# Eight head pairs written out, and the values five steps behind the scores instead of four

## The chip, the cores and the metric

The kernel runs on 1 core of one Trainium2 chip. The metric is the device time of the kernel in microseconds. Three runs of the kernel before gave 1167.05, 1167.48 and 1169.2 us, so its median is 1167.48 us.

## What is computed

One layer: attention with 16 heads over a latent of 64 channels, then a gated feed-forward part, each between layer norms and with a residual. The input is 2048 tokens by 256 channels in fp32. Cut to what matters here:

```python
q = (x @ wq.T).reshape(B, S, N_HEADS, QK_HEAD)           # 16 heads, 128 + 64 channels
q_lat = jnp.einsum('bshd,hdc->bshc', q_nope, wkv_b_h[:, :NOPE])
scores = (jnp.einsum('bshc,btc->bsht', q_lat, kv_cache) + jnp.einsum('bshr,btr->bsht', q_pe, k_pe)) * SCALE
scores = jnp.where(causal[None, :, None, :], scores, NEG_INF)
attn = jax.nn.softmax(scores, axis=-1)
out_lat = jnp.einsum('bsht,btc->bshc', attn, kv_cache)
out = jnp.einsum('bshc,hdc->bshd', out_lat, wkv_b_h[:, NOPE:])
return out.reshape(B, S, N_HEADS * VDIM) @ wo.T
```

## The kernel before

The kernel has three stages: a setup (layer norm, keys, values, first queries), the attention over 8 pairs of heads, and the output projection with the feed-forward part. The change is in the attention and at its two ends.

**Units and steps.** In each pair of heads the 16 query tiles of 128 tokens are taken as 8 units, a small tile j together with the big tile 15 - j. So each unit has 17 blocks of 128 x 128 scores per head, whatever j is. `plan_attention` cuts a unit into six steps, three per head: the first half of the big tile, the small tile, the second half of the big tile. A step has 1 to 8 blocks. A pair has 48 steps, the attention 384. In what follows k is a step of a pair (0 to 47).

**What one step goes through.** TensorE (PE) writes the scores of step k + 2 into one of three PSUM slots (`score`, three fp32r matmuls per four blocks, L724 to L729). VectorE takes the negative maximum (`maxima`, L1296), ScalarE the exponential (`exponentials`, L1036) and its fp16 high part (`high_probs`, L985), VectorE the low part (`low_probs`, L1303). SyncE then issues one DMA transpose of both parts into `probT` (`turn`, L326), and TensorE multiplies them by the values (`add_values`, L750 to L752, three matmuls per block). `add_values` of a step runs LAG = 4 iterations after the iteration of the same number. `prob16` and `probT` are rings of 34 blocks, which is just one unit; `turn` waits until the values of the last step that used its place are done, and `high_probs` until that step's transpose has landed.

**Side work.** Each unit needs queries. `project` (L638 to L640) computes them for unit j + 2, ScalarE copies them, GpSimd rotates a part (`rope_group`), `turn_query` (L704) transposes them on TensorE, ScalarE rounds them to `q_hi` (`high_queries`, L985), and VectorE takes `q_lo` (`low_queries`, L1289). The first score of a new unit, issued in the iteration with k % 6 == 4, waits for that `q_lo` (semaphore `q_lo_ok`). `turn_out` transposes finished outputs; `absorb`, `turn_wo` and `value_map` prepare head weights once a pair. The table `side` in `plan_attention` says in which iteration each is issued: every engine walks the same list, so a row of the table moves the work on all of them. All of it shares one PSUM bank, and the list `reader` makes TensorE wait until the last content is copied out. On each engine the side work of an iteration stands behind the step work of that iteration: on VectorE behind `maxima(k + 2)` and `low_probs(k)`.

```python
                        if nk % 6 == 0:
                            pe.wait_ge(s["q_lo_ok"], ...)
                        pe.wait_ge(s["exped"], p * STEPS + max(k, 1))
                        score(nk)
```

**The loop.** TensorE, ScalarE, VectorE and GpSimd run the pairs as a hardware loop of 4 turns over 2 pairs; SyncE's program has all 8 pairs written out. The loop's body is the same in each turn, so the first and the last turn do work that nobody needs: at the start VectorE fills `prob16` (L1186), six transposes (L315) and the values of four steps that do not exist run on it; at the end TensorE computes the scores of two steps, two projections, one set of queries and one `absorb` beyond the last pair, with the work behind them on the other engines. The first operation of the next stage, `high_out` on ScalarE, waits for GpSimd's `roped` of the last of these projections.

## Time and profile before

| What | Value |
|---|---|
| median of 3 runs | 1167.48 us |
| the profiled execution, its own time | 1169.36 us |
| its span, first to last instruction | 1167.6 us |
| mean granted TensorE clock | 0.977 |
| PE busy | 1046.6 us (90%) |
| DVE busy | 899.2 us (77%) |
| ACT busy | 791.4 us (68%) |
| POOL busy | 568.6 us (49%) |
| DMA queue q1, share of 16 engines | 80.3% |

The span is 1.8 us shorter than the execution's own time, since that includes what lies around the instructions. Setup takes the first 70 us, the attention the stretch from about 70 to 971 us, the rest the last 196 us. The 8 pairs begin (with the score of their step 2) at 70.65, 181.19, 294.46, 405.35, 522.08, 634.50, 747.51 and 858.89 us.

### The profile page before, as it was taken

To read this page: it belongs to the slowest core of one execution; us is meant where nothing else is said; L and a number is where in the kernel's file an instruction comes from. 1 tells how busy PE (TensorE), PEld (TensorE's weight loads), DVE (VectorE), ACT (ScalarE), POOL (GpSimd) and SP (SyncE) were. 2 spreads that over 40 slices of the span, in tenths; PEclk is the share of its full clock that TensorE was granted. 3 is DMA by queue.
4 is the path that set the end of the run, shared out by engine and by line. 5 is a ranking of instruction groups with operands and counts; after the bars stand their busy time and mean duration, and the time that the engine had idled before them with its cause. 6 is when DMAs were issued, how large, how long until landed. Compare 5 with 4: busy or idle time off the path is not lost.

```text
span 1167.6 us, 30622 instructions
## 1 busy us (share of the span) xinstructions
PE 1046.6 (90%) x11217; PEld 865.9 (74%) x11217; DVE 899.2 (77%) x1418; ACT 791.4 (68%) x1230; POOL 568.6 (49%) x996
## 2 busy tenths in 40 slices
PE   3678998999899989988999899889998997799996
PEld 2566887888678867867787788768876886677875
DVE  6667988788688877867888798778886985676674
ACT  1257887787678877867788788778886884433331
POOL 3443555455345544644464455445653552455532
PEclk9889999999999999999999999999999998999998
DMA  7039999999899989997999999999999997001100
GB/s 175 12 72 171 178 165 152 190 180 161 141 182 180 162 161 168 175 148 146 175 177 161 165 180 180 141 168 178 177 158 162 173 168 169 19 1 36 36 10 28
DMA packets 603816, 162.93 MB, mean 140 GB/s; under 512 B 590096, under 2 KB 603408, under 8 KB 603664
## 3 DMA queue, kind: packets, MB, share of 16 engines
q1 hardware_dynamic: 603664, 160.92, 80.3%
q8 instruction: 93, 1.52, 0.5%
q14 instruction: 59, 0.48, 0.1%
HBM read 13.93 MB, written 2.10 MB: 14 GB/s over the span
## 4 chain that ended last, share of the span: by engine, by line
PE 55%; DVE 16%; DMA 13%; issue 10%; POOL 3%; ACT 2%; SPq 1%; ACTq 0%; POOLq 0%; DVEq 0%
DMA probT<-prob 13%; PE scores L724 8%; PE scores L728 8%; PE scores L729 7%; DVE prob L1303 5%; PE latent L750 4%; DVE negmax L1296 4%; PE latent L752 3%; PE latent L751 3%; PE scores L638 3%; PE shared L638 2%; PE shared L639 2%; PE shared L640 2%; PE scores L639 2%; PE scores L640 2%
## 5 line engine op out<-in xcount | busy, mean ns | idle before, releaser
L1296 DVE TENSOR_REDUCE negmax<-scores 128x1 f32<-128x640 f32 (+7 forms) x386 | 349.1, 905 | 166.4 <-PE scores L729 164.4
L1303 DVE TENSOR_TENSOR prob<-prob 128x640 f16<-128x640 f32 (+7 forms) x384 | 363.1, 946 | 0.0
L1036 ACT ACTIVATE prob<-scores,negmax 128x640 f32<-128x640 f32 (+7 forms) x385 | 331.0, 860 | 7.3 <-DVE negmax L1296 5.8
L985 ACT ACTIVATE prob<-prob 128x640 f16<-128x640 f32 (+7 forms) x384 | 309.2, 805 | 15.8 <-issue 4.2
L724 PE MATMUL scores<-kT_hi,q_hi 128*128 128x512 f32 (+2 forms) x691 | 281.5, 407 | 18.2 <-issue 8.4
L750 PE MATMUL latent<-v_hi,probT 128*128 128x65 f16 x2197 | 247.5, 197 | 45.6 <-DMA probT<-prob 45.3
L750 PEld LDWEIGHTS latent<-v_hi,probT 128*128 128x128 f16 x2197 | 199.7, 97 | 100.4 <-DMA probT<-prob 62.1
L728 PE MATMUL scores<-kT_lo,q_hi 128*128 128x512 f32 (+2 forms) x691 | 270.0, 391 | 0.0
L729 PE MATMUL scores<-kT_hi,q_lo 128*128 128x512 f32 (+2 forms) x691 | 247.5, 358 | 0.0
L751 PE MATMUL latent<-v_lo,probT 128*128 128x64 f16 x2197 | 243.9, 193 | 0.0
L752 PE MATMUL latent<-v_hi,probT 128*128 128x65 f16 x2197 | 242.6, 193 | 0.0
L752 PEld LDWEIGHTS latent<-v_hi,probT 128*128 128x128 f16 x2197 | 206.2, 97 | 0.0
L751 PEld LDWEIGHTS latent<-v_lo,probT 128*128 128x128 f16 x2197 | 205.9, 100 | 0.0
L473 POOL TENSOR_TENSOR wsum<-weight,raw_out 128x4 f32<-128x4 f32 x65 | 32.7, 503 | 323.7 <-ACT weight L1052 323.7
L724 PEld LDWEIGHTS scores<-kT_hi,q_hi 128*128 128x128 f32 x691 | 132.2, 191 | 35.3 <-issue 15.0
L729 PEld LDWEIGHTS scores<-kT_hi,q_lo 128*128 128x128 f32 x691 | 132.6, 192 | 15.1
L728 PEld LDWEIGHTS scores<-kT_lo,q_hi 128*128 128x128 f32 x691 | 136.2, 197 | 6.1
L638 PE MATMUL shared<-w_hi,xT_hi 128*128 128x256 f32 x264 | 75.6, 287 | 1.4 <-DVE q_lo L1289 1.4
L479 POOL TENSOR_TENSOR norm_out<-raw_out,inverse 128x128 f32<-128x128 f32 x65 | 26.2, 403 | 103.5 <-DVE inverse L1310 103.5
L639 PE MATMUL shared<-w_lo,xT_hi 128*128 128x256 f32 x264 | 75.3, 285 | 0.0
L640 PE MATMUL shared<-w_hi,xT_lo 128*128 128x256 f32 x264 | 75.0, 284 | 0.0
L985 ACT ACTIVATE qn<-shared 128x512 f32<-128x512 f32 x66 | 39.4, 598 | 50.3 <-PE shared L640 50.0
(193 smaller groups left out, 1887.6 us busy)
## 6 DMA issues: line engine op xcount, KB each, us to landing
probT<-prob SPq DMA_TRANSPOSE x390, 4.3
wqn<-L_attn_wq SPq DMA_DIRECT2D x9, 256.0 KB, 3.5
out_T<-L_attn_x SPq DMA_DIRECT2D x4, 512.0 KB, 4.1
wo_sb<-L_attn_wo SPq DMA_DIRECT2D x16, 128.0 KB, 3.0
x_res<-L_attn_x SPq DMA_DIRECT2D x4, 512.0 KB, 3.5
out<-result SPq DMA_DIRECT2D x8, 256.0 KB, 2.1
wqr<-L_attn_wq SPq DMA_DIRECT2D x18, 64.0 KB, 3.0
w_int<-L_ffn_wq_down SPq DMA_DIRECT2D x2, 352.0 KB, 3.7
```

The lines of the kernel that those rows point to most:

```text
L638: pe.matmul(dst, w_h, x_h, start=start, stop=False)
L639: pe.matmul(dst, w_h, x_l, start=False, stop=False)
L724: pe.matmul(dst, qh, kh, start=True, stop=False)
L728: pe.matmul(dst, qh, kl, start=False, stop=False)
L729: return pe.matmul(dst, ql, kh, start=False, stop=True)
L750: pe.matmul(latent[:, c0:c0 + C + 1], probT[:, hi + n], v_hi[:, b, :], start=n == 0, stop=False)
L751: pe.matmul(latent[:, c0:c0 + C], probT[:, hi + n], v_lo[:, b, :], start=False, stop=False)
L752: m = pe.matmul(latent[:, c0:c0 + C + 1], probT[:, lo + n], v_hi[:, b, :], start=False, stop=n == nb - 1)
L985: return act.activation(dst, src, ACT.Copy, **kw)
L1036: act.activation(prob[:, k % PROB_SLOTS, 0:w], scores[:, k % SCORE_SLOTS, 0:w], ACT.Exp, bias=negmax[:, r, part:part + 1]).then_inc(s["exp ...
L1296: dve.tensor_reduce(negmax[:, st["unit"] % 2, st["part"]:st["part"] + 1], scores[:, k % SCORE_SLOTS, 0:st["nb"] * P], AX.X, ALU.max, negat ...
L1303: dve.tensor_tensor(split_of(k, 1), prob[:, k % PROB_SLOTS, 0:w], split_of(k, 0), ALU.subtract)\
```

## The change

It writes the pair loop out on all four engines, with the waits on constants instead of registers. It leaves out the work at both ends that nobody needed, and with it the offsets in the semaphore counts. It sets LAG to 5, so `add_values` runs five iterations behind, with rings, score slots and probability slots as they were. In the side table `turn_out` goes from k % 6 = 0 to 1, `turn_query` from 2 to 3, `project` from 4 to 5 (it follows LAG), `absorb` from step 35 to 38, `turn_wo` from 41 to 40 and `value_map` from 45 to 44. The wait of each unit's first score for `q_lo` stays in the iteration with k % 6 = 4. `weigh` and `scale`, which finish a unit, follow LAG too. In the next stage the values of the last five steps (instead of four) are spread over the first rounds of `attend(0)`.

```diff
-LAG = 4
+LAG = 5
...
-        side[6 * j].append(("turn_out", j - 2))
+        side[6 * j + 1].append(("turn_out", j - 2))
         side[6 * j + LAG].append(("project", j + 2))
-        side[(6 * j + 8) % len(steps)].append(("turn_query", j + 2 - UNITS * ((6 * j + 8) // len(steps))))
-    side[6 * 5 + 5].append(("absorb", 0))
-    side[6 * 6 + 5].append(("turn_wo", 0))
-    side[6 * 7 + 3].append(("value_map", 0))
+        side[(6 * j + 9) % len(steps)].append(("turn_query", j + 2 - UNITS * ((6 * j + 9) // len(steps))))
+    side[6 * 6 + 2].append(("absorb", 0))
+    side[6 * 6 + 4].append(("turn_wo", 0))
+    side[6 * 7 + 2].append(("value_map", 0))
...
+    def sides(p, k):
+
+        return [(what, j) for what, j in side[k]
+                if (p < PAIRS - 1 or what != "absorb" and (what not in ("project", "turn_query") or j < UNITS))
+                and (p > 0 or j >= 0)]
...
-            sp.wait_ge(s["slots_full"], 1)
-            for k in range(-TURN_SEMS, 0):
...
-                sp.wait_ge(s["split_lo"], p * STEPS + k + 3)
+                sp.wait_ge(s["split_lo"], p * STEPS + k + 1)
 
-                last = max(steps[k]["users"])
-                if p * STEPS + last >= -LAG:
-                    sp.wait_ge(s["valued"], p * STEPS + last + LAG + 2)
+                last = p * STEPS + max(steps[k]["users"])
+                if last >= 0:
+                    sp.wait_ge(s["valued"], last + 1)
...
-            with pe.Fori(0, PAIRS // 2) as two:
-                for p in (two * 2, two * 2 + 1):
-                    reader = [("qn_ok", p * UNITS + 2)]
...
+            for p in range(PAIRS):
+                for k in range(STEPS):
+                    nk = (k + 2) % STEPS
+                    if p * STEPS + k + 2 < PAIRS * STEPS:
                         if nk % 6 == 0:
 
                             pe.wait_ge(s["q_lo_ok"], p * UNITS + steps[nk]["unit"] + 1 + UNITS * (k + 2 == STEPS))
-                        pe.wait_ge(s["exped"], p * STEPS + max(k, 1))
+                        if p * STEPS + k > 0:
+                            pe.wait_ge(s["exped"], p * STEPS + k)
                         score(nk)
...
-            act.wait_ge(s["roped"], PAIRS * UNITS + 2)
+            act.wait_ge(s["roped"], PAIRS * UNITS)
...
-            dve.memset(prob16[:, :], 1.0).then_inc(s["slots_full"], 1)
```

How the order of instructions moves, at three places.

First TensorE, around the transposes of a unit's queries (`shared<-ident,qn`). `v_hi,probT` are the values, `kT_hi,q_hi` the scores. Before:

```order
L727 MATMUL scores<-mask,ident 128x128
...
L750 MATMUL latent<-v_hi,probT 128x65 [waits turned4]
...
L704 MATMUL shared<-ident,qn 128x128 [waits roped,out_T_ok]
L704 MATMUL shared<-ident,qn 128x128 x3
L791 REGISTER_ALU
L724 MATMUL scores<-kT_hi,q_hi 128x512 [waits exped]
...
L750 MATMUL latent<-v_hi,probT 128x65 [waits turned5]
...
L791 REGISTER_ALU [waits q_lo_ok]
L724 MATMUL scores<-kT_hi,q_hi 128x512 [waits exped]
```

And now:

```order
L710 MATMUL scores<-mask,ident 128x128
...
L733 MATMUL latent<-v_hi,probT 128x65 [waits turned4]
...
L687 MATMUL shared<-ident,qn 128x128 [waits roped,out_T_ok]
L687 MATMUL shared<-ident,qn 128x128 x3
L707 MATMUL scores<-kT_hi,q_hi 128x512 [waits exped,q_lo_ok]
```

Before, one score and the values of one step stood between the transposes and the wait for `q_lo_ok`; now the wait is in the very next row.

Second VectorE, around `q_lo` of the same unit. `negmax` is `maxima`, `prob<-prob` is `low_probs`. Before:

```order
L1296 TENSOR_REDUCE negmax<-scores 128x1 [waits scored]
L1303 TENSOR_TENSOR prob<-prob 128x896 [waits split_hi]
L1288 REGISTER_ALU
L1289 TENSOR_TENSOR q_lo<-shared,q_hi 128x512 [waits q_hi_ok]
L1295 REGISTER_ALU
L1296 TENSOR_REDUCE negmax<-scores 128x1 [waits scored]
L1303 TENSOR_TENSOR prob<-prob 128x1024 [waits split_hi]
L1295 REGISTER_ALU [waits below_ok]
L1296 TENSOR_REDUCE negmax<-scores 128x1 [waits scored]
```

And now:

```order
L1287 TENSOR_TENSOR prob<-prob 128x896 [waits split_hi]
L1280 TENSOR_REDUCE negmax<-scores 128x1 [waits scored]
L1287 TENSOR_TENSOR prob<-prob 128x1024 [waits split_hi]
L1273 TENSOR_TENSOR q_lo<-shared,q_hi 128x512 [waits q_hi_ok]
L1280 TENSOR_REDUCE negmax<-scores 128x1 [waits scored,below_ok]
```

`q_lo` has moved behind one more maximum and one more low part; the maximum after it is that of the new unit's first score, which TensorE issues only after `q_lo`.

Third ScalarE, at the end of the last pair. Before:

```order
L985 ACTIVATE qn<-shared 128x512 [waits projected]
L985 ACTIVATE prob<-prob 128x512 [waits exped,turned5]
L1032 REGISTER_ALU
L1036 ACTIVATE prob<-scores,negmax 128x1024 [waits split_lo,maxed]
L1067 REGISTER_ALU
L1067 COMPARE_AND_BRANCH
L985 ACTIVATE o_hi<-out_T 128x512 [waits o_used,roped]
```

And now:

```order
L1019 ACTIVATE prob<-scores,negmax 128x512 [waits split_lo,maxed]
L968 ACTIVATE raw_out<-latent 128x390 [waits valued]
L1037 ACTIVATE weight<-below 128x4 [waits below_ok]
L968 ACTIVATE prob<-prob 128x512 [waits exped,turned5]
L968 ACTIVATE o_hi<-out_T 128x512 [waits o_used,roped]
```

The copy of a projection, the exponential beyond the last step and the loop's branch are gone; `o_hi` follows the last high part.

## Rows read from the trace of the kernel before

**Rows 1.** The page: busy time (1).

```profile
PE 1046.6 (90%) x11217; PEld 865.9 (74%) x11217; DVE 899.2 (77%) x1418; ACT 791.4 (68%) x1230; POOL 568.6 (49%) x996
```

**Rows 2.** Waits of PE over the span: us in total, times, longest us.

```profile
PE latent L750 <- DMA probT<-prob: 45.3, 41, 3.0
...
PE scores L724 <- issue: 8.4, 2, 4.7
PE scores L724 <- ACT prob L1036: 5.0, 5, 3.3
...
PE scores L724 <- DVE q_lo L1289: 1.3, 6, 0.2
```

**Rows 3.** Timeline of PE, pair 2, steps 20 to 22: start us, us, what, [idle before].

```profile
343.98 0.63 PE L704 MATMUL shared<-ident,qn 128*128 128x128 f32 x4
344.37 0.48 PE L724 MATMUL scores<-kT_hi,q_hi 128*128 128x512 f32 x1
...
345.52 0.28 PE L729 MATMUL scores<-kT_hi,q_lo 128*128 128x256 f32 x1
345.64 0.20 PE L750 MATMUL latent<-v_hi,probT 128*128 128x65 f16 x1
...
346.20 0.20 PE L750 MATMUL latent<-v_hi,probT 128*128 128x65 f16 x1
...
346.69 0.50 PE L724 MATMUL scores<-kT_hi,q_hi 128*128 128x512 f32 x1 [0.23 <-DVE q_lo L1289]
```

**Rows 4.** Timeline of DVE in the same stretch.

```profile
345.02 0.94 DVE L1303 TENSOR_TENSOR prob<-prob 128x768 f16<-128x768 f32 x1
345.88 0.68 DVE L1289 TENSOR_TENSOR q_lo<-shared,q_hi 128x512 fp32r<-128x512 f32 x1
346.49 0.94 DVE L1296 TENSOR_REDUCE negmax<-scores 128x1 f32<-128x768 f32 x1
```

**Rows 5.** DVE's instructions by shape: busy us, mean ns, idle before.

```profile
L1296 DVE TENSOR_REDUCE negmax<-scores 128x1 f32<-128x1024 f32 x65 | 79.3, 1220 | 63.4 <-PE scores L729 63.4
L1303 DVE TENSOR_TENSOR prob<-prob 128x1024 f16<-128x1024 f32 x64 | 79.1, 1236 | 0.0
...
L1303 DVE TENSOR_TENSOR prob<-prob 128x640 f16<-128x640 f32 x80 | 70.8, 885 | 0.0
...
L1296 DVE TENSOR_REDUCE negmax<-scores 128x1 f32<-128x512 f32 x32 | 21.8, 681 | 9.8 <-PE scores L729 9.8
```

**Rows 6.** Timeline of SyncE's queue, start of pair 2: first and last of 17 issues.

```profile
300.05 1.95 SPq L326 DMA_TRANSPOSE probT<-prob  x1
...
322.01 1.55 SPq L326 DMA_TRANSPOSE probT<-prob  x1
```

**Rows 7.** Timeline of PE where the loop turns from pair 1 to pair 2.

```profile
294.46 0.79 PE L724 MATMUL scores<-kT_hi,q_hi 128*128 128x512 f32 x1 [3.70 <-issue]
```

**Rows 8.** Windows (length, busy, PEclk, DMA): after a wait; sum of 7 at half clock.

```profile
109.20:116.00 6.80, 6.80 (x92) 5.91 (x93) 3.91 (x8) 5.09 (x8) 2.90 (x7) 1.00 1.13 228
...
sum 27.30, PE 24.86 PEld 19.86 DVE 7.41 ACT 6.01 POOL 4.64; mean PE 3.55 PEld 2.84 DVE 1.06 ACT 0.86 POOL 0.66
```

**Rows 9.** Timeline of PE: three waits for a transpose.

```profile
109.17 0.20 PE L750 MATMUL latent<-v_hi,probT 128*128 128x65 f16 x1 [1.64 <-DMA probT<-prob]
...
440.89 0.20 PE L750 MATMUL latent<-v_hi,probT 128*128 128x65 f16 x1 [1.88 <-DMA probT<-prob]
...
882.57 0.20 PE L750 MATMUL latent<-v_hi,probT 128*128 128x65 f16 x1 [2.55 <-DMA probT<-prob]
```

**Rows 10.** DVE's first instruction, and the first load of x (issued at 1.22 us).

```profile
3.10 7.31 DVE L1186 MEMSET prob<- 128x8704 f16 x1 [3.10 <-issue]
...
DMA to landing us min/median/max: 4.4/4.4/4.4
```

**Rows 11.** Timeline of ACT and PE, first work after the attention.

```profile
975.77 0.63 ACT L985 ACTIVATE o_hi<-out_T 128x512 fp32r<-128x512 f32 x1 [4.21 <-POOL qn L426]
...
977.27 0.77 PE L638 MATMUL scores<-o_hi,gmap_hi 128*128 128x512 f32 x1 [6.08 <-DVE o_lo L1468]
```

More of the change, by code:

```diff
@@ L741, in add_values @@
                 st = steps[k]
[L742 to L744 removed]
+                if k % 6 == 0 and p * UNITS + st["unit"] > 0:
+                    pe.wait_ge(s["raw_ok"], p * UNITS + st["unit"])
                 pe.wait_ge(s[f"turned{k % TURN_SEMS}"], turned_in(p, k))
@@ L780, in _ @@
             pe.wait_ge(s["k_lo_ok"], 4)
-            with pe.Fori(0, PAIRS // 2) as two:
-                for p in (two * 2, two * 2 + 1):
-                    reader = [("qn_ok", p * UNITS + 2)]
-                    for k in range(STEPS):
-                        nk = (k + 2) % STEPS
+            reader = [("qn_ok", 2)]
+            for p in range(PAIRS):
+                for k in range(STEPS):
+                    nk = (k + 2) % STEPS
+                    if p * STEPS + k + 2 < PAIRS * STEPS:
@@ L788, in _ @@
                         if nk % 6 == 0:
                             pe.wait_ge(s["q_lo_ok"], p * UNITS + steps[nk]["unit"] + 1 + UNITS * (k + 2 == STEPS))
-                        pe.wait_ge(s["exped"], p * STEPS + max(k, 1))
+                        if p * STEPS + k > 0:
+                            pe.wait_ge(s["exped"], p * STEPS + k)
                         score(nk)
-                        before = [what for what, j in side[k]] == ["project"]
-                        if not before:
-                            add_values(p, k - LAG)
@@ L829, in _ @@
-                        if before:
-                            add_values(p, k - LAG)
-                    assert reader[0][0] == "qn_ok"
+                    before = [what for what, j in sides(p, k)] == ["project"]
+                    if not before and p * STEPS + k >= LAG:
+                        add_values(p, k - LAG)
+                    for what, j in sides(p, k):
+                        for name, value in reader:
+                            pe.wait_ge(s[name], value)
+                        if what == "project":
+                            if j == UNITS:
+                                pe.wait_ge(s["w_split"], p + 2)
+                            project(j % UNITS)
+                            reader = [("qn_ok", p * UNITS + j + 1)]
+                        elif what == "turn_query":
+                            pe.wait_ge(s["roped"], p * UNITS + j + 1)
+                            turn_query(j % 2)
+                            reader = [("q_lo_ok", p * UNITS + j + 1)]
+                        elif what == "absorb":
+                            pe.wait_ge(s["head_w"], p * 64 + 128)
+                            absorb()
+                            reader = [("absorbed_sb", p + 2)]
+                        elif what == "turn_wo":
+                            pe.wait_ge(s["head_v"], p * 64 + 64)
+                            for h in range(2):
+                                for a in range(KT):
+                                    m = pe.transpose(shared[:, h * D + a * P:h * D + (a + 1) * P],
+                                                     wo_sb[:, a, h, :], ident[:, :])
+                            m.then_inc(s["wo_turned"], 1)
+                            reader = [("wo_T_ok", p + 1)]
+                        elif what == "value_map":
+                            for h in range(2):
+                                m = pe.matmul(shared[:, 0:D], wvb[:, h, :], wo_T[:, h, :], start=h == 0, stop=h == 1)
+                            m.then_inc(s["gmapped"], 1)
+                            reader = [("gmap_sb", p + 1)]
+                        elif what == "turn_out":
+                            turn_out(p * UNITS + j, j % 2)
+                            reader = [("out_T_ok", p * UNITS + j + 1)]
@@ L834, in _ @@
+                    if before and p * STEPS + k >= LAG:
+                        add_values(p, k - LAG)
             wide0, wide1 = scores[:, 0], scores[:, 1]
@@ L943, in _ @@
             attend(0, between_first)
-            pe.wait_ge(s["qn_ok"], PAIRS * UNITS + 2)
+            for name, value in reader:
+                pe.wait_ge(s[name], value)
             turn_out(LAST - 1, 0, 0)
@@ new lines, in _ @@
+            for p in range(PAIRS):
+                for k in range(STEPS):
+                    if p * STEPS + k + 2 < PAIRS * STEPS:
+                        if (k + 2) % 6 == 0 and p * STEPS + k + 2 >= 12:
+                            dve.wait_ge(s["below_ok"], p * UNITS + (k + 2) // 6 - 1)
+                        maxima((k + 2) % STEPS, p * STEPS + k + 2)
+                    low_probs(k, p * STEPS + k)
+                    for what, j in finishes(p, k):
+                        r = j % 2
+                        if what == "least":
+                            dve.wait_ge(s["maxed"], p * STEPS + 6 * j + 6)
+                            both = negmax[:, r, 0:4].rearrange("p (a b) -> p a b", b=2)
+                            dve.tensor_tensor(negall[:, r], both[:, :, 0], both[:, :, 1], ALU.min)\
+                                .then_inc(s["least_ok"], 1)
+                        elif what == "scale":
+                            invert(p * UNITS + j, r)
+                    for what, j in sides(p, k):
+                        if what == "turn_query":
+                            low_queries(j % 4, p * UNITS + j + 1)
+                        elif what == "absorb":
+                            take_absorbed(p + 2)
```

230 lines of the change are left out of this document (79 added, 151 removed).

## The prediction

> **What bounds it now.** I read the page's busy times first, then TensorE's waits, then the timeline at the places that the change moves. TensorE is busy 1046.6 of 1167.6 us [rows 1], so in the attention every microsecond that it waits counts. Its largest wait there is for transposes: 45.3 us in 41 waits, none over 3.0 us [rows 2]. They fall at the start of each pair, where SyncE has eight weight loads between nine transposes: its queue issues without a break from 300.05 to 323.56 us [rows 6], and the landings fall behind. The second group are the three turns of the loop. One costs 3.70 us [rows 7]; the longest of the two put down to "issue" is 4.7, and the third shows as the 3.3 us behind "ACT prob" [rows 2]: 8.4 + 3.3 = 11.7 us. A third wait looks harmless: the first score of a unit stands 0.23 us for `q_lo` [rows 3], 1.3 us over all units that show it [rows 2]. What the reader is to see is how exact that is: `q_lo` runs from 345.88 to 346.56 [rows 4] and the score starts at 346.69 [rows 3]. Whole work of an iteration stands between the transposes of the queries and this score, and it just covers the way over ScalarE and VectorE. There is no slack left.
>
> **The new wait.** The change moves the transposes one iteration later and leaves the score that needs them where it was, so that cover is gone. VectorE must now finish, after the last score before the transposes, the maximum of that score, the low part of two steps earlier, and `q_lo`. In the unit with most blocks these are 8 and 8 blocks, 1.22 + 1.24 us; in the last unit 4 and 5 blocks, 0.68 + 0.89 us [rows 5]; the sizes between fall evenly, so the mean is 2.01 us. `q_lo` adds 0.68; each instruction starts 0.08 us before the recorded end of the one ahead (345.02 + 0.94 against 345.88), so 0.16 comes off [rows 4]; the hand-over to TensorE is 0.13 (346.56 to 346.69). From the score's recorded end that is 2.66 us. Meanwhile TensorE has the values of one step, which start 0.16 us before that recorded end (345.64 against 345.80) and take 0.093 us a block (345.64 to 346.20 is six blocks), for 1 to 8 blocks 0.42 in the mean, and the transposes, 0.39 (343.98 to 344.37) [rows 3]. It is ready at 0.65, so it waits 2.0 us; by unit this runs from 1.3 (5 and 4 blocks, 7 blocks of values) to 2.6 (8 and 7 blocks, 1 of values). About 0.1 of it is there before, so I take 1.9. There are 63 such turns (64 units less the first, whose queries the setup makes): **+120 us**; bounds 1.3 and 2.6 for all of them, 82 and 164. Behind the waiting score stand all later scores and values, and VectorE and ScalarE wait for those scores; nothing can be done ahead on these queues.
>
> **What goes.** The transposes get one more iteration, about 2.3 us (a pair of 110.9 us over 48), and each new wait delays the values by 1.9 more; the longest wait was 3.0 [rows 2]. So I take all of them off. A recorded wait hides 0.16 us more, since a values matmul is recorded for 0.20 us while the next follows 0.03 to 0.1 later [rows 3]: 45.3 + 41 x 0.16 = **-52 us**; bounds -40 and -52. The rings do not bite: in ten of 48 steps `turn` waits for values five steps back, now issued in its own iteration, at 345.64 in the example [rows 3], while the low part of that iteration comes after the maximum of 346.49 [rows 4]. Turns of the loop: **-12 us**.
>
> **The clock.** The granted clock stood at 0.5 in seven stretches of the attention, 27.3 us together [rows 8], which costs half, 13.7 us. The wait of 1.88 us at 440.89 [rows 9] is followed by one from 441.2; the wait of 1.64 us at 109.17 [rows 9] is followed by full clock [rows 8]. The wait of 2.55 us at 882.57 [rows 9] has none behind it either; in the timeline, of six waits for transposes from 1.88 to 3.0 us four are followed by such a stretch. The new waits of 1.9 us or more are those of the first four units of a pair, 32 in all; I let half of them be followed by such a stretch, which costs about 1.7 us: 16 x 1.7 = 27, less the 13.7 that go with their causes: **+14 us**; bounds -14 (none) and +93 (all 63). The Trainium skill, "TensorE: Matmul & The Clock Gate" (section on HAM oscillation), says that a kernel which alternates matmuls with waits keeps dropping to the slow clock and pays half speed after each. By that rule the upper bound would hold and the sum be 79 us higher.
>
> **The ends.** VectorE's first instruction, the fill of `prob16`, lasts from 3.10 to 10.41 us; the x that the next one reads was issued at 1.22 and landed 4.4 us later [rows 10]. So setup can start 4.7 us sooner; other loads are near, so **-4 us** (bounds -2 and -5). In the last pair one projection, one set of transposes and the `absorb` ahead of the last needed score go, 1.4 (twelve matmuls of 256 columns, half the work of those that take 0.23 us per 512), 0.4 and about 1.2: **-3 us**. At the end TensorE stood 6.08 us, and ScalarE's `o_hi` 4.21 us for a rotation that nobody needs [rows 11]. ScalarE also drops one copy and one exponential, about 1.7 us, so `o_hi` can start 5.9 us sooner: **-6 us** (bounds -2 and -8). The six transposes and the values of steps that do not exist hide behind VectorE at the start: nothing.
>
> Sum: 120 - 52 - 12 + 14 - 4 - 3 - 6 = +57. The profiled execution took 1169.4 us, 1.9 above the median, so 1226.4 becomes **1224.5 us**.
>
> **The rivals.**
> *The clock falls after every new wait.* Then the clock term is +93: 1303 us. For it: the wait of 1.88 us. Against it: the one of 1.64 us and that of 2.55 us [rows 9], with full clock behind them; half of the new waits should be under 1.9. Chance 0.07.
> *The waits for transposes stay.* If they come from what the DMA engines can move and not from when they are issued, the later values only meet them later: +52, 1276 us. For it: the DMA share at 1.13 in a stretch without a wait [rows 8]. Against it: later in the pair no step waits at the same rate of work. Chance 0.07.
> *Faster: the new wait is too short to matter.* What goes is 52 + 12 + 14 + 4 + 3 + 6 = 91 us, so the wait decides at 91 / 63 = 1.45 us a turn. If TensorE's own stop lets VectorE run so far ahead that only `q_lo` and ScalarE's rounding are left, about 0.68 + 0.6 less the 0.13 that overlap, 1.1 us remain: 69 - 91 = -22, 1145.5 us. Against it: the maximum must follow a score that TensorE has only just issued, and the low part stands behind it in VectorE's row, so neither can be ahead. The Trainium skill, "Runtime: NRT & Kernel Launch" (Instruction fetch mechanics), says that a taken branch breaks the sequential prefetch and that kernels therefore do better unrolled; it speaks for this side, and the 3.70 us [rows 7] agree, but that is one of the seven terms. Chance 0.07.
> *It does not do what it says.* The order of instructions shows the wait directly behind the transposes, so this has no chance of its own.
>
> **How the numbers follow.** The forecast has 0.79. Its own spread: 0.3 us on each new wait is 19 us, eight stretches of low clock more or less 14 us, the transposes 12, the ends 5; together about 26 us. So the range is 1198 to 1250 us, which leaves out the rivals and a little of the forecast, 2 in 10. A measurement of this kernel tells 0.2% from no change, 2.3 us. The faster rival gives 0.06 for faster and 0.01 for the same, the low tail of the forecast 0.01 more for the same; slower 0.92.
>
> **What would show it.** TensorE's waits should list "scores <- DVE q_lo" with some 63 entries and 105 to 125 us (recorded gaps are 0.2 shorter), and its waits for transposes under 8 us. The pairs should be 119 to 123 us long, all eight alike. No stop should stand between pairs, and 15 to 25 stretches at half clock should show. The first `o_hi` should follow the last low part within 1 us, and the first statistics start near 6 us. The prediction is wrong if the q_lo waits are under 1.45 us in the mean, or if waits for transposes stay beside them.

## The result, and the profile of the changed kernel

The changed kernel takes **1223.32 us** (median of 4 runs, 1220.41 to 1229.06) against 1168.27 us for the kernel before on the same chip: ratio **1.048**, 95% interval 1.044 to 1.052. It is slower by 55 us, 1.2 us from the predicted 1224.5. Its profiled execution took 1220.41 us, with a span of 1218.6; it was the shortest of the four, while that of the kernel before, 1169.36 us, was longer than any of its four runs, so the two profiles lie only 51 us apart.

Busy time and the chain that ended last (parts 1 and 4 of the page), to be held against [rows 1]:

```profile
PE 1048.6 (86%) x11102; PEld 862.8 (71%) x11102; DVE 891.9 (73%) x1411; ACT 792.2 (65%) x1222; POOL 561.5 (46%) x974
...
PE 60%; DVE 29%; issue 3%; ACT 3%; POOL 2%; DMA 2%; SPq 0%; POOLq 0%; ACTq 0%; DVEq 0%
```

TensorE is as busy as before, in a span 51 us longer: what was added is waiting. TensorE's waits (us in total, times, longest) say for what, and answer to [rows 2]:

```profile
PE scores L707 <- DVE q_lo L1273: 111.2, 63, 3.3
...
PE latent L733 <- DMA probT<-prob: 1.4, 3, 0.9
```

The 45.3 us for transposes are gone, the 8.4 us of "issue" too, and 63 waits of 1.76 us stand in their place. How one of them is made up shows in the timelines at the place of [rows 3] and [rows 4]. TensorE (start, us, what, idle before):

```profile
357.72 0.28 PE L712 MATMUL scores<-kT_hi,q_lo 128*128 128x256 f32 x1
357.84 0.20 PE L733 MATMUL latent<-v_hi,probT 128*128 128x65 f16 x1
...
358.12 0.63 PE L687 MATMUL shared<-ident,qn 128*128 128x128 f32 x4
360.73 0.50 PE L707 MATMUL scores<-kT_hi,q_hi 128*128 128x512 f32 x1 [1.98 <-DVE q_lo L1273]
```

VectorE in the same stretch:

```profile
358.14 0.94 DVE L1280 TENSOR_REDUCE negmax<-scores 128x1 f32<-128x768 f32 x1
359.00 1.07 DVE L1287 TENSOR_TENSOR prob<-prob 128x896 f16<-128x896 f32 x1
360.00 0.68 DVE L1273 TENSOR_TENSOR q_lo<-shared,q_hi 128x512 fp32r<-128x512 f32 x1
```

The score ends at 358.00. Maximum, low part and `q_lo` then follow each other without a gap until 360.68, and 0.05 us later the score that needs them starts. It is the row of three that the prediction named. From the end of the score to the start of the next it is 2.73 us here, and 2.66 there.

The ends, against [rows 10] and [rows 11]. VectorE's timeline: its first instruction, and the first conversion of the quantised weights behind the attention:

```profile
5.32 1.41 DVE L1191 BATCH_NORM_STATS2 stats<-out_T 128x6 f32<-128x256 f32 x4 [5.32 <-DMA out_T<-L_attn_x]
...
1028.66 0.43 DVE L1334 TENSOR_SCALAR w_flt<-w_int 128x512 f32<-128x512 int32 x1 [3.04 <-DMA w_int<-L_ffn_wq_gate]
```

TensorE's timeline: its first score, and its first work behind the attention; and ScalarE's first `o_hi`:

```profile
57.93 0.63 PE L707 MATMUL scores<-kT_hi,q_hi 128*128 128x512 f32 x1
...
1023.34 0.77 PE L622 MATMUL scores<-o_hi,gmap_hi 128*128 128x512 f32 x1 [1.23 <-DVE o_lo L1452]
```

```profile
1021.57 2.18 ACT L968 ACTIVATE o_hi<-out_T 128x512 fp32r<-128x512 f32 x4
```

SyncE's queue at that time, the last transposes and the first loads of these weights:

```profile
1019.51 5.70 SPq L332 DMA_TRANSPOSE probT<-prob  x3
1025.47 3.00 SPq L371 DMA_DIRECT2D w_int<-L_ffn_wq_gate  x6
```

The changed kernel's difference splits so (profiled executions): from the start to the first score of step 2, 70.65 us before and 63.47 now, **-7.2**; from there to the first score of the last step, 893.1 and 953.0, **+59.8**; from there to the end, 203.8 and 202.2, **-1.6**.

### The profile page after: what moved, and what is told of

Same layout as the page of the kernel before. It is cut to its first block, busy times and chain, and to the rows that moved or that the text cites. A ratio compares the mean times of both kernels' runs of the same rounds, so it can differ in the third digit from the quotient of the medians.

```text
span 1218.6 us, 28358 instructions
## 1 busy us (share of the span) xinstructions
PE 1048.6 (86%) x11102; PEld 862.8 (71%) x11102; DVE 891.9 (73%) x1411; ACT 792.2 (65%) x1222; POOL 561.5 (46%) x974
## 3 DMA queue, kind: packets, MB, share of 16 engines
q8 instruction: 86, 1.41, 0.5%
## 4 chain that ended last, share of the span: by engine, by line
PE 60%; DVE 29%; issue 3%; ACT 3%; POOL 2%; DMA 2%; SPq 0%; POOLq 0%; ACTq 0%; DVEq 0%
DVE prob L1287 12%; PE scores L707 11%; DVE negmax L1280 10%; PE scores L711 9%; PE scores L712 8%; PE latent L733 4%; PE latent L735 4%; PE latent L734 4%; DVE q_lo L1273 3%; PE scores L622 3%; PE shared L622 3%; PE shared L623 3%; PE shared L624 3%; PE scores L623 2%; PE scores L624 2%
## 5 line engine op out<-in xcount | busy, mean ns | idle before, releaser
L1280 DVE TENSOR_REDUCE negmax<-scores 128x1 f32<-128x640 f32 (+7 forms) x384 | 349.4, 910 | 222.7 <-PE scores L712 220.7
L707 PE MATMUL scores<-kT_hi,q_hi 128*128 128x512 f32 (+2 forms) x688 | 282.3, 410 | 114.5 <-DVE q_lo L1273 111.2
L1287 DVE TENSOR_TENSOR prob<-prob 128x640 f16<-128x640 f32 (+7 forms) x384 | 371.1, 966 | 3.5 <-ACT prob L968 2.1
L476 POOL TENSOR_TENSOR wsum<-weight,raw_out 128x4 f32<-128x4 f32 x64 | 25.9, 405 | 352.6 <-ACT weight L1037 352.6
L968 ACT ACTIVATE raw_out<-latent 128x390 f32<-128x390 f32 x64 | 31.8, 497 | 121.9 <-PE latent L735 121.9
L482 POOL TENSOR_TENSOR norm_out<-raw_out,inverse 128x128 f32<-128x128 f32 x64 | 26.4, 412 | 100.9 <-DVE inverse L1294 100.9
```

The source lines that it names most:

```text
L707: pe.matmul(dst, qh, kh, start=True, stop=False)
L968: return act.activation(dst, src, ACT.Copy, **kw)
L1280: dve.tensor_reduce(negmax[:, st["unit"] % 2, st["part"]:st["part"] + 1], scores[:, k % SCORE_SLOTS, 0:st["nb"] * P], AX.X, ALU.max, negat ...
L1287: dve.tensor_tensor(split_of(k, 1), prob[:, k % PROB_SLOTS, 0:w], split_of(k, 0), ALU.subtract)\
```

## The experiments

All ratios are against the kernel before on the same chip. "Changed kernel" is the one whose profile stands above. The question was which of three things makes the 55 us: the entry of the table that moves the transposes of the queries, the fifth step of lag, or the writing out. The second question was whether the terms that are hard to tell apart in one trace (transposes' waits, clock, ends) are what the prediction took them for. An iteration is one pass of the loop over the 48 steps of a pair. A stretch at half clock is one in which the profile shows TensorE's granted clock at 0.5 (1.2 in place of 2.4 GHz).

**e1_query_early**: the changed kernel, queries back where they were.

```diff
-        side[(6 * j + 9) % len(steps)].append(("turn_query", ...
+        side[(6 * j + 8) % len(steps)].append(("turn_query", ...
-    side[6 * 6 + 2].append(("absorb", 0))
-    side[6 * 6 + 4].append(("turn_wo", 0))
-    side[6 * 7 + 2].append(("value_map", 0))
+    side[6 * 6].append(("absorb", 0))
+    side[6 * 7].append(("turn_wo", 0))
+    side[6 * 7 + 3].append(("value_map", 0))
```

> The changed kernel with the transposes of the queries one iteration earlier (6j + 8, where they stood before); the values still trail by five steps, the pairs are written out. Theory (the whole loss is the new wait: one iteration of cover between the transposes and the score that reads them): TensorE's list shows 'scores <- DVE q_lo' with under 20 us in place of 111.2, its waits for transposes stay under 8 us, a pair takes 108 to 110.5 us in place of 119.5, and the time is 1223.3 - 8 x 10 = 1143, within 1125 to 1150 us, below the kernel before. Rival A (the fifth step of lag costs by itself, through the rings or the longer way of values): over 1195 us. Rival B (the cover only moves: the transposes now wait for GpSimd's rotation, which starts an iteration later): q_lo gone, but 'queries <- POOL roped' with 20 to 60 us, 1155 to 1190 us.

Measured: 1187.2 us, ratio 1.015 (1.012 to 1.018). My theory failed, and the time is that of rival B (1155 to 1190), with more waiting than the 20 to 60 us it allowed. TensorE's waits:

```profile
PE shared L687 <- POOL qn L429: 80.3, 54, 3.2
...
PE latent L733 <- DMA probT<-prob: 3.6, 3, 1.9
...
PE scores L707 <- DVE q_lo L1273: 1.7, 1, 1.7
```

The waits for `q_lo` are gone, and 54 waits of 1.49 us for GpSimd's rotation have come. The projection is put at `6j + LAG`; with lag 5 it starts one iteration later, while the score keeps its place. So there is one iteration less between projection and score, and it is missing somewhere: behind the transposes (the changed kernel) or ahead of them (this one). The second place costs 36 us less, 1187.2 against 1223.3.

**e2_written_out**: only the writing out is left of the change.

```diff
-LAG = 5
+LAG = 4
-        side[6 * j + 1].append(("turn_out", j - 2))
+        side[6 * j].append(("turn_out", j - 2))
-        side[(6 * j + 9) % len(steps)].append(("turn_query", ...
+        side[(6 * j + 8) % len(steps)].append(("turn_query", ...
-    side[6 * 6 + 2].append(("absorb", 0))
-    side[6 * 6 + 4].append(("turn_wo", 0))
-    side[6 * 7 + 2].append(("value_map", 0))
+    side[6 * 5 + 5].append(("absorb", 0))
+    side[6 * 6 + 5].append(("turn_wo", 0))
+    side[6 * 7 + 3].append(("value_map", 0))
```

> The changed kernel with lag 4 and the table of before: only the writing out, the ends and the unneeded work of the last pair are left of the change. Theory: against the kernel before it saves the turns of the loop (12), the setup (7 as the trace of the changed kernel shows), the tail (2), the last pair's work (3) and a few stretches at half clock (up to 7): 1168.3 - 24 to 31, so 1137 to 1146 us; waits for transposes stay at 40 to 50 us in some 41 entries; q_lo under 5 us. Rival (long straight code costs a stop of its own somewhere, as the turns of the loop did): over 1155 us with new 'issue' time in the chain.

Measured: 1131.0 us, ratio 0.970 (0.967 to 0.973), 6 us below the expected 1137 to 1146.

```profile
PE latent L733 <- DMA probT<-prob: 42.4, 46, 2.4
...
PE scores L707 <- DVE q_lo L1273: 1.9, 2, 1.7
```

The waits for transposes stay, as expected. In the attention TensorE is at half clock for 10.2 us in three stretches, before for 27.3 in seven [rows 8]. A stretch at half clock is taken to cost half its length. The trace's sum: turns of the loop 12, clock 8.6, last pair 2, setup 6.5, transposes' waits 3, end 4.3 (of which 3.3 are clock), together 36 of the 40.4 us between the two profiled executions (36.3 between the medians). What I had too small were the clock (up to 7), the end (2) and the transposes' waits (nothing). Three of the seven stretches at half clock of the kernel before begin in or right behind the turns of its loop, at 294.40 ([rows 7] is that turn), 519.68 and 748.37 us, so the turns cost more than their stops.

**e3_out_query_late**: e2 with one entry changed.

```diff
-        side[(6 * j + 8) % len(steps)].append(("turn_query", ...
+        side[(6 * j + 9) % len(steps)].append(("turn_query", ...
```

> As e2_written_out (written out, lag 4) with one entry of the table changed: the transposes of the queries at 6j + 9 in place of 6j + 8. Theory (it is this entry that costs): some 63 q_lo waits, 95 to 125 us together, and the waits for transposes shrink, since each wait for q_lo gives them time too, to 10 to 30 us; 1200 to 1225 us. Rival (the entry is cheap at lag 4, and it takes lag 5 with it to cost 55 us): under 1180 us.

Measured: 1228.95 us, ratio 1.050 (1.045 to 1.054): this single entry costs **98 us**. The time is 4 us above what I expected, the waits are as expected; the last line are those of the pair's last unit, which the weights' matmul now takes first:

```profile
PE scores L707 <- DVE q_lo L1273: 94.5, 56, 3.3
PE shared L806 <- DVE q_lo L1273: 12.9, 7, 1.9
PE latent L733 <- DMA probT<-prob: 10.4, 18, 1.5
```

At lag 4, too, the waits for transposes fall, from 42.4 to 10.4: 32 us of that gain come with the new waits, without a fifth step. The clock is the other large part. In the attention this kernel has 17 stretches at half clock, 61 us, where e2 has three with 10 us. The new waits (107.4 less e2's 1.9), the 32.0 saved and half of the 51 us more at half clock (26) make 99 us, and the attention is 100.7 us longer than e2's (964.2 against 863.5).

**e4_loop_lag5**: the kernel before, as a loop, with the changed kernel's lag and table.

```diff
-LAG = 4
+LAG = 5
-        side[6 * j].append(("turn_out", j - 2))
+        side[6 * j + 1].append(("turn_out", j - 2))
-        side[(6 * j + 8) % len(steps)].append(("turn_query", ...
+        side[(6 * j + 9) % len(steps)].append(("turn_query", ...
-    side[6 * 5 + 5].append(("absorb", 0))
-    side[6 * 6 + 5].append(("turn_wo", 0))
-    side[6 * 7 + 3].append(("value_map", 0))
+    side[6 * 6 + 2].append(("absorb", 0))
+    side[6 * 6 + 4].append(("turn_wo", 0))
+    side[6 * 7 + 2].append(("value_map", 0))
```

> The kernel before, still a loop with its dummy steps, with lag 5 and the moved table of the change: the other half of the change alone. Theory (the parts add up): the changed kernel plus the turns of the loop 12, the setup 7, the tail 2, the last pair 3: 1223.3 + 24 = 1247, within 1235 to 1258 us; q_lo again some 63 waits of 105 to 120 us together. Rival (with TensorE waiting 2 us in each unit the turns of the loop hide behind other waits, so the writing out gains less here than at lag 4): 1225 to 1235 us.

Measured: 1260.8 us, ratio 1.080 (1.076 to 1.084), 3 us above the expected range. Writing out gains 37.5 us here (1260.8 less 1223.3) and 36.3 at lag 4: it adds up with the rest, but its size is 36, not the 24 that I had worked out.

**e5_low_ahead**: the changed kernel, `q_lo` ahead of the low part on VectorE.

```diff
+                    query = [j for what, j in sides(p, k) if what == "turn_query"]
+                    for j in query:
+                        low_queries(j % 4, p * UNITS + j + 1)
                     low_probs(k, p * STEPS + k)
...
                     for what, j in sides(p, k):
-                        if what == "turn_query":
-                            low_queries(j % 4, p * UNITS + j + 1)
-                        elif what == "absorb":
+                        if what == "absorb":
```

> The changed kernel with one thing exchanged: in the iteration of the transposes VectorE makes q_lo ahead of the low part of the scores, not behind it. Theory (each new wait holds the maximum, the low part and q_lo in a row; the low part is 1.07 us of it in the mean): a q_lo wait falls from 1.76 to 0.7 or 0.9 us (ScalarE's rounding, which then ends last, sets the floor), 45 to 60 us over 63 waits in place of 111.2, and the time to 1223.3 - 55 = 1168, within 1155 to 1185 us, though the low part, 0.7 us later, may hold up ScalarE and SyncE. Rival (ScalarE, not VectorE's row, sets the wait: its rounding of the queries stands behind its exponential): the waits stay over 95 us and the time over 1205 us.

Measured: 1191.0 us, ratio 1.021 (1.019 to 1.024), above the expected 1155 to 1185; the waits are at 91.2 us, far over my 45 to 60 and just under the rival's 95.

```profile
PE scores L707 <- DVE q_lo L1273: 91.2, 63, 2.6
```

Both engines have their share. Of 63 waits 61 are 1.41 to 1.45 us long. Around 348 us the transposes end at 347.57 and the score that waited starts at 349.02. Between them stand one instruction of ScalarE and one of VectorE (timelines, start and us):

```profile
347.66 0.59 ACT L968 ACTIVATE q_hi<-shared 128x512 fp32r<-128x512 f32 x1
```

```profile
348.28 0.69 DVE L1273 TENSOR_TENSOR q_lo<-shared,q_hi 128x512 fp32r<-128x512 f32 x1 [0.39 <-ACT q_hi L968]
```

Rounding 0.59, `q_lo` 0.69 and the hand-overs make 1.41: it is the floor of this order, whatever else VectorE does. I had left the rounding out of my 0.7 to 0.9. In the changed kernel the last units of a pair already stand on this floor (1.41 each), and VectorE's row only adds to it in the others. The time fell by 32 us, the waits by 20. The rest is clock: of eleven stretches at half clock in the attention (41 us) two are left (7 us), 34 us less, and half of that is some 17 us. With the waits for transposes, which rise from 1.4 to 4.3, this makes 34 us for an attention that is 31.3 us shorter (921.7 against 953.0). What takes the other 3 us back stays open.

**e8_lag5_project_early**: e1 with the projection where it stood before.

```diff
-        side[6 * j + LAG].append(("project", j + 2))
+        side[6 * j + 4].append(("project", j + 2))
```

> As e1_query_early (written out, lag 5, transposes of the queries at 6j + 8) with the projection at 6j + 4 in place of 6j + 5, where it stood in the kernel before. Theory (lag 5 by itself costs nothing; in e1 it costs because the projection is tied to it and starts an iteration later, so that GpSimd's rotation, 80.3 us of waits, is late): the waits for 'POOL qn' fall from 80.3 to under 10 us, no q_lo waits, waits for transposes under 8 us in place of the 42.4 of e2_written_out; 1131.0 - 38 = 1093, within 1085 to 1105 us. Rival (the fifth step costs by itself): over 1131 us, without waits for GpSimd.

Measured: 1294.3 us, ratio 1.108 (1.106 to 1.111), the worst of all, where I expected 1093. Neither theory nor rival names what stands in the trace:

```profile
PE shared L718 <- POOLq L490: 138.0, 61, 3.1
```

GpSimd's timeline shows the queue that I had not followed. The rotation of the next queries (L424 to L429) now stands between the weights of a unit (L476) and the scaling of its outputs (L482 to L489), which TensorE's transposes (L718) need:

```profile
300.62 0.46 POOL L424 TENSOR_TENSOR rope_t<-qn,cos_sb 128x128 f32<-128x128 f32 x1
...
302.43 0.92 POOL L428 TENSOR_TENSOR qn<-rope_t 128x128 f32<-128x128 f32 x1
303.31 0.46 POOL L429 TENSOR_TENSOR qn<-rope_t 128x128 f32<-128x128 f32 x1
303.73 0.40 POOL L482 TENSOR_TENSOR norm_out<-raw_out,inverse 128x128 f32<-128x128 f32 x1
```

The weights and the scaling are tied to the lag by a second rule of the planner, and the fifth step had moved them behind the projection's iteration. The waits are 2.3 us long in the mean and up to 3.1, and TensorE is at half clock for 147 us of the attention, in 43 stretches.

**e11_lag5_out_later**: e8 with the transposes of the outputs two iterations later.

```diff
-        side[6 * j + 1].append(("turn_out", j - 2))
+        side[6 * j + 3].append(("turn_out", j - 2))
-    side[6 * 7].append(("turn_wo", 0))
-    side[6 * 7 + 3].append(("value_map", 0))
+    side[6 * 6 + 5].append(("turn_wo", 0))
+    side[6 * 7 + 1].append(("value_map", 0))
```

> As e8_lag5_project_early (lag 5, projection at 6j + 4, transposes of the queries at 6j + 8) with the transposes of the outputs at 6j + 3 in place of 6j + 1 (and the work on the value weights at 41 and 43, so that no two stand in one iteration). Theory: at e8 the rotation of 4 us stood on GpSimd ahead of the scaling of the outputs, which lag 5 had moved one iteration later, and TensorE's transposes of the outputs waited 138.0 us for it, 2.26 each, with half clock after most of them; two iterations, 4.5 us, more are enough to hide it. Then no wait is left in the attention but a few us of transposes: the 42.4 us of e2_written_out go, 1131.0 - 42 + up to 10 for the clock, so 1089 within 1080 to 1102 us; GpSimd waits under 10 us in TensorE's list. Rival (lag 5 has a cost of its own in the rings or in the longer way): over 1118 us, the time of e6_out_loads_later, with waits by another name.

Measured: 1127.5 us, ratio 0.966 (0.964 to 0.968): the waits for GpSimd are gone, and the time is still 38 us above the theory.

```profile
PE latent L733 <- DMA probT<-prob: 23.6, 23, 2.3
PE shared L718 <- DVE q_lo L1273: 12.1, 24, 1.0
```

Lag 5 without a stop elsewhere has waits for transposes again, 23.6 us, which the changed kernel (1.4), e1 (3.6) and e8 (3.8) do not have. The fifth step without a new stop takes off 19 of e2's 42.4 us, or 10 of the 33.5 that the same code shows in e10. The 12.1 us of another kind come with the new place of the outputs' transposes, one iteration behind those of the queries: both use the one shared PSUM bank, and `q_lo` still reads it.

**e6_out_loads_later**: e2 with SyncE's weight loads at other iterations.

```diff
-                    if k < 4 and p < PAIRS - 1:
+                    if 14 <= k < 18 and p < PAIRS - 1:
...
-                        load_key_weights(p + 1, k)
-                    elif 4 <= k < 8:
+                        load_key_weights(p + 1, k - 14)
+                    elif 20 <= k < 24:
...
-                        load_value_weights(p, k - 4)
+                        load_value_weights(p, k - 20)
```

> As e2_written_out (written out, lag 4, the table of before) with SyncE's eight weight loads of a pair moved from iterations 0 to 7 to iterations 14 to 17 and 20 to 23. Theory (the waits for transposes come from when SyncE issues, its queue running behind under nine transposes and eight loads in a row): the waits move to these iterations and shrink, since the ring there is the same but the steps differ, or stay if the queue is as tight there: 42.4 us become 10 to 30, and the time 1100 to 1122 us. Rival (they come from the transposes at a unit's change themselves, whatever the loads do): 38 to 45 us of waits at the same iterations of a pair, 1128 to 1134 us.

Measured: 1117.9 us, ratio 0.959 (0.956 to 0.961).

```profile
PE latent L733 <- DMA probT<-prob: 30.8, 33, 2.6
```

The waits follow the loads: in e2 33 of 42.4 us stood in iterations 6 to 13, here 27 of 30.8 stand in iterations 19 to 32 and 0.6 in 6 to 13. That ties them to the loads. Whether by the time that the loads take in SyncE's queue or by what they transfer, this run can't tell. 30.8 us is just above the 10 to 30 that I expected; the time is within its range.

**e9_lag5_project_loads**: e8 with these later loads.

> e8_lag5_project_early and the later loads of e6_out_loads_later together. Theory: with five steps of lag the transposes are in time wherever the loads stand, so it takes the time of e8 within 0.3%. Rival (SyncE's queue still holds something up at lag 5): 5 to 10 us below e8.

Measured: 1292.5 us, ratio 1.106 (1.104 to 1.109), the same as e8. The time is what I expected, but as in e8 waits for GpSimd, 142.1 us, cover everything else, so it says nothing of lag 5 itself. Against e6 it shows that the same edit is worth 13 us where nothing else stops TensorE, and nothing that these runs can tell where something does.

**e10_fill_back**: e2 with the fill again.

```diff
+            dve.memset(prob16[:, :], 1.0)
             x_all = out_T[:, PAIRS - 2:PAIRS, :].rearrange(...
```

> As e2_written_out with the fill of prob16 put back as VectorE's first instruction (7.3 us, nothing reads it). Theory (the setup's gain of 6 to 7 us is this fill alone, and I had sized it too small with 4.7 less a remainder): the first score of the first pair starts 4.5 to 7 us later than at e2, 1131.0 + 6 = 1137, within 1134 to 1139 us. Rival (the fill was hidden behind the loads, and the gain came from the dummy scores, maxima, transposes and values ahead of the first pair): within 2 us of e2.

Measured: 1132.1 us, ratio 0.970 (0.968 to 0.972), on another chip than e2's 0.970 (0.967 to 0.973). That is within 2 us of e2, as the rival had it, but the total varies by more than the 4 us in question. The traces can say more: TensorE's first score starts at 58.73 in e2 and in this kernel at

```profile
62.76 0.63 PE L707 MATMUL scores<-kT_hi,q_hi 128*128 128x512 f32 x1
```

and at 64.81 in the kernel before. That is 4.0 us for the fill, somewhat under the 4.5 to 7 that I expected. The size is not sharp. In the eleven traces without the fill, whose setup is the same code, this score starts between 57.77 (e6) and 60.65 us (e11). The 2.1 us between e10 and the kernel before lie within that spread (e4, also a loop, starts at 63.62), so no gain beyond the fill is shown. The waits for transposes were 33.5 us in this execution, against 42.4 in e2, without a difference in that part of the code: so much they vary, which is enough to hide the fill in the total.

**e12_loads_spread** and **e13_lag5_loads_spread**: e2 and e11 with the eight loads one by one.

```diff
-                    if k < 4 and p < PAIRS - 1:
+                    if k in (2, 6, 10, 14) and p < PAIRS - 1:
...
-                        load_key_weights(p + 1, k)
-                    elif 4 <= k < 8:
+                        load_key_weights(p + 1, k // 4)
+                    elif k in (18, 22, 26, 30):
...
-                        load_value_weights(p, k - 4)
+                        load_value_weights(p, (k - 18) // 4)
```

> As e2_written_out (written out, lag 4, the table of before) with the eight weight loads of a pair spread one by one over iterations 2, 6, 10, ... 30. Theory (a wait for transposes is SyncE's queue running behind where loads stand one behind the other between the transposes; moved as two blocks in e6 the waits moved with them, to iterations 19 to 28, and fell from 42.4 to 30.8 us): singly spread each load has three transposes' time to be caught up with, the waits fall to 8 to 20 us, and the time from 1131.0 by 20 to 30 to 1101 to 1113 us. Rival (the waits come from what the transfers move, or from the steps of the ring, not from the queue): over 25 us of waits and 1115 to 1131 us.

> As e11_lag5_out_later (lag 5 with projection, queries and outputs at places where none waits) with the same spread loads. There 23.6 us of waits for transposes are left, 18.9 of them in iterations 8 to 14, behind the loads. Theory: they fall under 6 us, and the time from 1127.5 by 15 to 22 to 1105 to 1113 us, no better than lag 4 with spread loads, as lag 5 pays 12.1 us of waits for q_lo ahead of the outputs. Rival (it is the ring at lag 5 that holds the transposes up): the waits stay over 15 us, over 1118 us.

Measured: e12 1120.3 us, ratio 0.960 (0.957 to 0.962), with 35.4 us of waits for transposes in 38, as the rival had it. e13 1113.5 us, ratio **0.954** (0.952 to 0.956), with

```profile
PE latent L733 <- DMA probT<-prob: 16.1, 25, 2.1
...
PE shared L718 <- DVE q_lo L1273: 7.6, 13, 1.0
```

The waits are the rival's (over 15; the theory had under 6), while the time lies between the theory's (1105 to 1113) and the rival's (over 1118). At lag 4 spreading the loads helps no more than moving them as blocks, so loads that stand one behind the other are at most part of the cause. What else makes the transposes late stays open. e13 is the fastest kernel of the study, 55 us below the kernel before.

## Why the prediction was right

The time and the sign were right, and so was the main cause: e3 makes it at lag 4 with one entry, and e1 takes it away. Of the seven terms of the sum four were off in size (clock, setup, last pair, tail), and for a fifth, the transposes' waits, the reason given covers only a part.

- **The new wait, +120.** Right. The list shows 63 waits and 111.2 us, within the predicted 105 to 125; less 1.3 that was there before, that is 110. The 0.2 us that the prediction takes as hidden in each would make it 122, but that part isn't shown: see the sum below. By unit they run from 1.41 to 2.4 us (one of 3.3 at the start); the predicted spread was 1.3 to 2.6. What the prediction did not see is that the short ones are held up by ScalarE's rounding and not by VectorE's row (e5). e3 shows that this one entry does it at either lag: 98 us net.
- **The transposes' waits, -52.** The size is right, 45.3 to 1.4. The prediction gave two causes, the extra iteration and TensorE's own stops. The stops can do most of it: 42.4 to 10.4 at lag 4 (e3), while the fifth step without them leaves 23.6 (e11). The rival "they stay" was wrong for this kernel, and half right for one without the new wait.
- **The turns of the loop, -12.** No stop between pairs is left. But writing out gained 36 us at lag 4 (e2) and 37.5 at lag 5 (e4), where the terms for it (turns 12, ends 10, last pair 3) gave 25. The missing part is mainly clock (in e2 8.6 us in the attention and 3.3 at the end), which the prediction had put under its own term.
- **The clock, +14.** Mis-sized. Eleven stretches at half clock, 41 us together, for the 16 expected to be new; against 27.3 before [rows 8] that is **+7**. The prediction let half of the waits of 1.9 us and more be followed by one, and fewer were. The Trainium skill, "TensorE: Matmul & The Clock Gate" (HAM oscillation), tells of a kernel that waits some 3 to 5 us for a DMA before each group of matmuls and starts every group at the slow clock. The prediction read it for waits of any length, and by that the sum would have been 79 us higher; the new waits were 1.4 to 3.3 us long, and the trace has 11 such stretches for 63 of them.
- **The setup, -4.** Mis-sized, -7.2 in this trace. The fill is some 4.0 of it (e10), as predicted. The rest is no more than two executions of the same setup differ: in the eleven traces of the written-out kernels without the fill the setup ends 4.4 to 7.3 us sooner than before.
- **The last pair, -3.** Mis-sized, about -1. From its step 2 to its last score the last pair takes 111.8 us. Less half of its time at half clock (3.4 us) that is 108.4, and worked out in the same way, and less their few waits for transposes, pairs 1 to 6 take 109.4 to 109.9. In e2 it is 94.1 against 95.7 to 96.6, so -2; in the kernel before, where nothing is dropped, 96.1 against 95.7 to 96.4.
- **The tail, -6.** The first matmul of `o_hi` starts 6.9 us after the last step's score, before 13.5: 6.6 sooner, as predicted. Then 5.0 of it is given back, which the prediction did not have. SyncE issues the weights `w_int` behind the last transpose, 9.0 us after that score, and before it did so 12.2 us after it (its queue at 975.95 below). So they come only 3.1 us sooner, VectorE is ready first, and it waits 3.04 us for them. [Rows 11] do not show this, since nothing waited for these loads as long as the outputs were late. A stretch of 3.41 us at half clock from 1041.63, which the trace before does not have there, can be up to 1.7 of the rest. -1.6 is left.

```profile
975.95 2.79 SPq L365 DMA_DIRECT2D w_int<-L_ffn_wq_gate  x6
```

The sum of the terms for the attention was 67, measured 59.8; setup and tail -10, measured -8.8. The recorded sizes alone (110 for the new wait, -44 for the transposes, -12, +7, -1) make 60, so the hidden parts, some 13 us on the one side and 7 on the other, are not needed to reach what was measured. Between the two profiled executions the sum is 51 us, 6 below the forecast's 57. Between the medians it is 55, as the profiled execution of the changed kernel was its shortest. The 1.2 us between forecast and result are misses on both sides and the choice of executions: luck, not precision. Pairs of 119.1 to 122.6 us were as predicted (119 to 123), the 11 stretches were not (15 to 25).

One thing the prediction should have had: it treated the lag and the place of the queries as one decision. The window from projection to score had become shorter by the lag, and this was in the table to be read.

## What to carry to other kernels

When a lag is changed, list everything that is placed by it, and for each chain across engines (projection, rotation, transposes, rounding, score) count the iterations between each member and the next, before and after. Here one iteration less ahead of the transposes cost 56 us (e1 against e2, the fifth step of lag included), and one moved from behind them to ahead of them cost 98 (e3 against e2). A gain from removed waits is only safe if what removes them is not another wait: take the stop away and look again. And a stop of 2.5 us on TensorE costs more against one of 1.5 us than its length says, as in these runs it was nearly always the longer ones that had the slow clock behind them.

## What the runs showed of the hardware

**The granted clock falls behind longer stops.** In e5, of TensorE's 61 stops of 1.25 to 1.5 us one had a stretch at half clock that began in it or shortly behind it (counted in the timeline from 64 to 1110 us). In the changed kernel it was 1 of 38 stops of 1.0 to 1.75 us, 6 of 26 of 1.75 to 2.25 and all 6 longer ones; in e8, of 59 stops over 1.25 us, 45. Taken together, the attention of the fourteen kernels has such a stretch for 1 of 178 stops of 1.0 to 1.5 us, 5 of 80 of 1.5 to 1.75, 80 of 151 of 1.75 to 2.25 and 82 of 101 longer ones. Length alone does not decide: in e2 it was 2 of the 8 stops of 1.75 us and more. The same form of stop at 344.86 (2.15 us) and 360.73 (1.98) of the changed kernel had these behind it (window, length, busy of PE, PEld, DVE, ACT, POOL, PEclk, DMA share, GB/s):

```profile
345.31:348.71 3.40, 3.40 (x29) 2.58 (x28) 1.49 (x2) 0.38 (x1) 0.00 (x0) 0.50 1.08 203
...
360.70:367.00 6.30, 6.27 (x74) 5.57 (x74) 3.44 (x7) 3.75 (x8) 1.58 (x5) 1.00 1.13 150
```

**GpSimd is held up by VectorE.** The rotation's six instructions take 0.46 us each, and now and then 0.9 to 1.5. In e1, around 300 us, GpSimd and VectorE:

```profile
298.68 0.47 POOL L424 TENSOR_TENSOR rope_t<-qn,cos_sb 128x128 f32<-128x128 f32 x1
299.11 1.45 POOL L425 TENSOR_TENSOR rope_t<-qn,sin_sb 128x128 f32<-128x128 f32 x1
300.52 0.46 POOL L426 TENSOR_TENSOR rope_t<-qn,sin_sb 128x128 f32<-128x128 f32 x1
```

```profile
298.77 1.46 DVE L1287 TENSOR_TENSOR prob<-prob 128x1024 f16<-128x1024 f32 x1
300.15 1.21 DVE L1280 TENSOR_REDUCE negmax<-scores 128x1 f32<-128x1024 f32 x1
```

The long one starts under a low part (L1287) and ends 0.33 us behind it; the next, under a maximum (L1280), is short again. In e1's attention 100 of the 372 instructions of the rotation take over 0.85 us. All of them began while a low part ran (127 did so), and none of the 214 that began during a maximum did. The last of the six, which the transposes wait for, has a median of 1.04 us in this run against 0.46 to 0.47 for the others. Part of e1's 80.3 us of waits is therefore not GpSimd's own work. The Trainium skill, "SBUF — State Buffer" (Who interferes with whom), says that a VectorE instruction with two inputs from SBUF contends with a GpSimd instruction that reads SBUF, and that one with at most one such input, outside its two-port modes, does not. The low part has two such inputs and the maximum reads PSUM, so the trace agrees.
